# A six-stage decoder on one core: additions in halves, a later norm, another order of copies, and earlier router logits

## The edit

Stage 2: GpSimd adds sequences 0 and 1 of a group, then takes the former group's reciprocal deviation, then adds sequences 2 and 3; ACT's norm of the group in front moves from behind the third sequence to behind the fourth. Stage 0: the former group's transposition moves behind the products with the values, its copy on ACT to the end of the step, and the exponential of the second half behind the copy of the turned second half. Stage 4: 24 of the 28 early logits are made in three parts among the last sequences, and four before the last transposition's step. In stages 2 and 5 the choice of the two experts works on the shifted logits, beside ACT's exponential, with two passes fewer. At the end of all stages but the last nobody waits for the last store any more; the readers of those rows do.

```diff
...
 
 def all_stored(c, sp):
 
-    sp.wait_ge(c.y_stored, (c.n0 + NG) * 16 + 16)
+    if c.last:
+        sp.wait_ge(c.y_stored, (c.n0 + NG) * 16 + 16)
+
+
+def stored_before(c, engine):
+
+    engine.wait_ge(c.y_stored, (c.n0 + 1) * 16)
 
 
 def load_late(c, sp):
...
                 q = 2 * s + half
                 pe.wait_ge(normed, g * (2 * S) + (q + 1))
                 pe.wait_ge(probsT_copied, g * (2 * S) + (q + 1))
-                if s == TAIL - 1 and half == 1 and former and not c.last:
+                if s == TAIL and half == 1 and former and not c.last:
                     pe.wait_ge(c.yT_copied, g + n0 + 1)
                 for m in range(4):
                     last = pe.transpose(probsT_bank[half][:, m * P:(m + 1) * P], probs[:, q % 4, m, :],
...
                     if before:
                         transpose_probs(g, s - 1, 0, former)
                     project_next(0, 3)
-                    if s == TAIL and former:
-                        pe.wait_ge(probsT_copied, g * (2 * S) + 2 * (s - 1) + 2 if before else g * (2 * S) + 2)
-                        tail_pe(c, pe, g - 1 + n0, probsT_bank[1])
                     if before:
                         transpose_probs(g, s - 1, 1, former)
                     project_next(1, 4)
                     if before:
                         times_v(g, s - 1)
+                    if s == TAIL and former:
+                        pe.wait_ge(probsT_copied, g * (2 * S) + 2 * (s - 1) + 4 if before else g * (2 * S) + 2)
+                        tail_pe(c, pe, g - 1 + n0, probsT_bank[1])
                     project_next(5)
 
             def first():
...
                     copy_next(2)
                     if before:
                         copy_probsT(g, s - 1, 0)
+                    copy_next(0, 3)
+                    if before:
+                        copy_probsT(g, s - 1, 1)
                     if now:
                         exp(g, s, 1)
-                    copy_next(0, 3)
+                    copy_next(1, 4, 5)
                     if s == TAIL and former:
                         tail_act(c, act, g - 1 + n0, probsT_bank[1])
-                    if before:
-                        copy_probsT(g, s - 1, 1)
-                    copy_next(1, 4, 5)
 
             def first():
                 for ch in range(CH):
...
     FRONT = ["k", "q", "v"] if tempered else ["k", "v"]
     SIDE = [["k"], ["mlp0", "q"], ["mlp1", "mlp2", "mlp3"], ["v"]] if tempered else [[], ["k"], ["v"], []]
     BIASED, RESIDUAL, NORM, TAIL = ((2, 3), (3, 2), (3, 3), (3, 3)) if tempered else ((1, 2), (2, 0), (2, 1), (2, 3))
+    ROUTED = {(LAST, 1): range(0, c.early)} if tempered else \
+        {(LAST - 1, 1): range(0, 8), (LAST - 1, 2): range(8, 16), (LAST - 1, 3): range(16, 24), (LAST, 1): range(24, c.early)}
     sem, bank = c.sem, c.bank
     memory = ExitStack()
     sb = stage_memory(nc, memory)
...
 
             def add_bias(n):
                 rows = rows_of(c, n - n0)
+                stored_before(c, pool)
                 pool.tensor_tensor(rows, rows, w["bo"][:, :].unsqueeze(1).broadcast_to([P, G, P]),
                                    ALU.add).then_inc(xs_biased, 1)
 
...
                 for i, name in enumerate(FRONT):
                     project(0, name, i, i % 2)
 
-            def early_logits():
+            def early_logits(some):
 
                 pe.wait_ge(shift_done, B + 1)
-                pe.wait_ge(c.yT_copied, n0 + NG)
-                for b in range(c.early):
+                pe.wait_ge(c.yT_copied, n0 + some[-1] // G + 2)
+                for b in some:
                     pe.matmul(c.bank(0)[:, b * E:(b + 1) * E], c.xT_all[:, b * P:(b + 1) * P], c.router[:, :],
                               start=True, stop=True)
 
...
                         pe.wait_ge(outT_copied, at.at(j, TURN + 1) + 2 if values else B + 1)
                         if not values:
                             pe.wait_ge(c.yT_copied, n + 1)
-                        if at.k == LAST:
-                            early_logits()
                         tail_pe(c, pe, n, pv_bank)
+                    if (at.k, j) in ROUTED:
+                        early_logits(ROUTED[at.k, j])
 
             pe.wait_ge(zeros_set, 1)
             if not tempered:
...
         def spread(values):
             return values[:, :].unsqueeze(2).broadcast_to(wide)
 
-        def pick(values, out):
-
-            dve.tensor_reduce(best[:, :], values[:, :, :], X, ALU.max)
-            dve.drain()
-            dve.tensor_tensor(key[:, :, :], values[:, :, :], spread(best), ALU.is_equal)
-            dve.drain()
-            dve.tensor_tensor(key[:, :, :], key[:, :, :], order, ALU.mult)
-            dve.drain()
+        def first_of_equal(out):
+
             dve.tensor_reduce(best[:, :], key[:, :, :], X, ALU.max)
             dve.drain()
             dve.tensor_tensor(out[:, :, :], key[:, :, :], spread(best), ALU.is_equal)
             dve.drain()
 
+        shifted, w = self.shifted, self.w
         dve.wait_ge(self.logits_done, 1)
         dve.tensor_reduce(best[:, :], logits, X, ALU.max)
         dve.drain()
-        dve.tensor_tensor(self.shifted[:, :, :], logits, spread(best), ALU.subtract).then_inc(self.shift_done, 1)
+        dve.tensor_tensor(shifted[:, :, :], logits, spread(best), ALU.subtract).then_inc(self.shift_done, 1)
+        dve.drain()
+        dve.scalar_tensor_tensor(key[:, :, :], shifted[:, :, :], 0.0, order, ALU.is_equal, ALU.mult)
+        dve.drain()
+        first_of_equal(chosen)
+        dve.scalar_tensor_tensor(left[:, :, :], chosen[:, :, :], -3e38, shifted[:, :, :], ALU.mult, ALU.add)
+        dve.drain()
+        dve.tensor_reduce(best[:, :], left[:, :, :], X, ALU.max)
+        dve.drain()
+        dve.tensor_tensor(key[:, :, :], left[:, :, :], spread(best), ALU.is_equal)
+        dve.drain()
+        dve.tensor_tensor(key[:, :, :], key[:, :, :], order, ALU.mult)
         dve.wait_ge(self.exp_done, 1)
         dve.tensor_reduce(self.total[:, :], probs[:, :, :], X, ALU.add)
         dve.drain()
         dve.reciprocal(self.inverse[:, :], self.total[:, :])
+        first_of_equal(w)
+        dve.tensor_tensor(probs[:, :, :], probs[:, :, :], spread(self.inverse), ALU.mult)
+        dve.tensor_tensor(chosen[:, :, :], chosen[:, :, :], w[:, :, :], ALU.add)
         dve.drain()
-        dve.tensor_tensor(probs[:, :, :], probs[:, :, :], spread(self.inverse), ALU.mult)
-        dve.drain()
-        pick(probs, chosen)
-        dve.scalar_tensor_tensor(left[:, :, :], chosen[:, :, :], -2.0, probs[:, :, :], ALU.mult, ALU.add)
-        dve.drain()
-        pick(left, self.w)
-        dve.tensor_tensor(chosen[:, :, :], chosen[:, :, :], self.w[:, :, :], ALU.add)
-        dve.drain()
-        dve.tensor_tensor(self.w[:, :, :], probs[:, :, :], chosen[:, :, :], ALU.mult)
+        dve.tensor_tensor(w[:, :, :], probs[:, :, :], chosen[:, :, :], ALU.mult)
         dve.drain()
 
 
...
 
         @block.gpsimd
         def _(pool):
-            def add(g):
-                p = g % 2
-                pool.wait_ge(scaled_done, (g + 1) * G)
-                pool.tensor_tensor(scaled[:, p, :, 0:2, :], scaled[:, p, :, 0:2, :], scaled[:, p, :, 2:4, :], ALU.add)
+            def add(g, two):
+
+                p, some = g % 2, slice(two[0], two[-1] + 1)
+                pool.wait_ge(scaled_done, seq(g, two[-1]) + 1)
+                pool.tensor_tensor(scaled[:, p, some, 0:2, :], scaled[:, p, some, 0:2, :], scaled[:, p, some, 2:4, :], ALU.add)
                 pool.drain()
-                pool.tensor_tensor(scaled[:, p, :, 0, :], scaled[:, p, :, 0, :], scaled[:, p, :, 1, :], ALU.add)
+                pool.tensor_tensor(scaled[:, p, some, 0, :], scaled[:, p, some, 0, :], scaled[:, p, some, 1, :], ALU.add)
                 pool.drain()
-                pool.wait_ge(low_added, (g + 1) * G)
-                pool.tensor_tensor(rows[:, p, :, :], rows[:, p, :, :], scaled[:, p, :, 0, :], ALU.add)\
-                    .then_inc(c.resid_done, 1)
+                pool.wait_ge(low_added, seq(g, two[-1]) + 1)
+                last = pool.tensor_tensor(rows[:, p, some, :], rows[:, p, some, :], scaled[:, p, some, 0, :], ALU.add)
+                if two[-1] == G - 1:
+                    last.then_inc(c.resid_done, 1)
 
             for g in range(NG):
+                add(g, (0, 1))
                 if g > 0:
                     tail_pool(c, pool, g - 1 + n0, True)
-                add(g)
+                add(g, (2, 3))
+            pool.wait_ge(c.y_normed, NG - 2 + n0 + 1)
             tail_pool(c, pool, NG - 1 + n0, True)
 
         @block.tensor
...
                 b, p = seq(g, j), g % 2
                 if j == 0 and g >= 2:
                     act.wait_ge(c.y_normed, g - 2 + n0 + 1)
+                if j == 0 and g == NG - 1:
+                    stored_before(c, act)
                 act.activation(rows[:, p, j, :], c.x_all[:, b, :], ACT.Identity, bias=bias[:, b:b + 1]).then_inc(biased, 1)
```

(4 more changed lines are left out.)

## The computation

```python
x = _layernorm(x + causal_attention(x))              # stage 0: 16 heads, 64 wide
x = _layernorm(x + tempered_cross_attention(x, ctx)) # stage 1: 77 context tokens, 16 heads
x = _layernorm(x + linear_experts(x))                # stage 2: 8 linear experts, best 2
x = _layernorm(x + mamba(x))                         # stage 3: selective scan
x = _layernorm(x + cross_attention(ctx, x))          # stage 4
x = _layernorm(x + gated_experts(x))                 # stage 5: 8 gated experts, best 2

# the linear experts
probs = softmax(x @ router_w.T)
topk_vals, topk_idx = top_k(probs, 2)
topk_w = topk_vals / (topk_vals.sum(-1) + 1e-6)
out = sum over the two chosen e of (x @ expert_e + probs_e) * topk_w_e
```

## Where the time went without the edit

| stretch (us from the start) | work in it | PE busy | DVE busy | ACT busy | POOL busy | granted clock |
|---|---|---|---|---|---|---|
| 0 to 600 | stage 0, start of 1 | 510.14 | 343.73 | 304.36 | 152.56 | 0.96 |
| 600 to 893 | stage 1 | 222.19 | 218.58 | 222.73 | 193.50 | 0.76 |
| 893 to 1020 | stage 2 | 75.12 | 61.92 | 63.05 | 51.40 | 0.81 |
| 1020 to 1500 | stage 3 | 413.12 | 428.07 | 284.80 | 334.01 | 0.93 |
| 1500 to 1798 | end of 3, stage 4 | 241.49 | 241.92 | 158.22 | 177.38 | 0.90 |
| 1798 to 2057 | stage 5 | 239.18 | 166.00 | 113.82 | 94.84 | 0.95 |

### One profiled run, no edit

One profiled execution on the slowest core, in us unless ns is written; L12 is line 12 of the kernel. 1 busy time (PEld: TensorE's weight loads), 2 busy tenths in 40 slices (PEclk: granted clock), 3 DMA queues, 4 the chain that ended last, 5 costly groups with the idle time before them and its releaser, 6 DMA issues. The chain is left out here.

```text
span 2057.2 us, 32930 instructions
## 1 busy us (share of the span) xinstructions
PE 1701.2 (83%) x10810; PEld 1042.2 (51%) x10810; DVE 1460.2 (71%) x2147; ACT 1147.0 (56%) x1973; POOL 1003.7 (49%) x846
## 2 busy tenths in 40 slices
PE   6999999999657777776478898888975899889997
PEld 5777777777425555642223333333422566744443
DVE  3555665565499888344349999999995899666665
ACT  3555555555358887735465665566651567534444
POOL 1222222222237666714437777777675567424333
PEclk9999999999858786779789999999988899889999
DMA  4000000000000000000022101221021010000000
GB/s 143 11 12 15 10 15 10 10 15 11 12 7 4 18 8 11 6 11 21 21 83 82 68 29 79 87 87 67 26 87 46 12 39 27 17 1 11 5 10 15
DMA packets 30950, 64.32 MB, mean 31 GB/s; under 512 B 5319, under 2 KB 18068, under 8 KB 26644
## 3 DMA queue, kind: packets, MB, share of 16 engines
q1 hardware_dynamic: 30868, 63.26, 8.4%
HBM read 48.30 MB, written 2.36 MB: 25 GB/s over the span
## 5 line engine op out<-in xcount | busy, mean ns | idle before, releaser
L1769 POOL TENSOR_TENSOR m_state<-m_state,m_c_wide 128x512 f32<-128x512 f32 x256 | 335.1, 1333 | 133.9 <-DVE m_state L2036 133.9
L235 POOL TENSOR_TENSOR probs<-probs,row_inv 128x512 f32<-128x512 f32 x128 | 130.4, 1039 | 387.2 <-DVE row_inv L443 387.2
L2036 DVE TENSOR_TENSOR_SCAN m_state<-m_decay,psum 128x1024 f32<-128x1024 f32 x128 | 292.6, 2286 | 10.8
L1851 PE MATMUL psum<-m_state,w_ident 128*128 128x512 f32 x512 | 258.5, 627 | 9.6 <-POOL m_state L1769 9.1
L432 DVE TENSOR_REDUCE row_max<-psum 128x4 f32<-128x512 f32 x128 | 87.8, 686 | 201.8 <-PE psum L281 201.7
L1964 ACT ACTIVATE m_decay<-m_delta,m_minus_a 128x508 f32<-128x508 f32 x256 | 166.8, 709 | 112.8 <-DVE m_state L2036 76.2
L669 POOL TENSOR_TENSOR s_probs<-s_probs,s_row_inv 128x1232 f32<-128x1232 f32 x64 | 143.8, 2247 | 111.0 <-DVE s_row_inv L1025 110.9
L787 PE MATMUL psum<-w_ident,s_probs 128*77 128x128 f32 x1024 | 172.7, 313 | 25.6 <-POOL s_probs L669 14.4
L920 ACT ACTIVATE s_probsT<-psum 77x512 f32<-77x512 f32 x256 | 143.4, 588 | 58.0 <-PE psum L787 57.0
L787 PEld LDWEIGHTS psum<-w_ident,s_probs 128*77 128x77 f32 x1024 | 131.7, 168 | 77.8 <-issue 32.2
L376 ACT ACTIVATE probs<-probs 128x512 f32<-128x512 f32 x128 | 80.7, 631 | 155.4 <-DVE probs L434 155.4
(11 more groups left out here) (269 smaller groups left out, 3925.3 us busy)
## 6 DMA issues: line engine op xcount, KB each, us to landing
m_c_wide<-m_c_scratch SPq DMA_DIRECT2D x32, 1024.0 KB, 6.2
x_all<-ys SPq DMA_DIRECT2D x40, 256.0 KB, 2.3
ctxTs<-in_ctxT SPq DMA_DIRECT2D x16, 154.0 KB, 2.2
xTs<-in_xT SPq DMA_DIRECT2D x8, 256.0 KB, 2.7
xs<-in_x SPq DMA_DIRECT2D x8, 256.0 KB, 2.8
s_xT<-xT_all SPq DMA_DIRECT2D x8, 256.0 KB, 2.5
out<-ys SPq DMA_DIRECT2D x8, 256.0 KB, 2.3
w_f_w<-in_f_w SPq DMA_DIRECT2D x3, 512.0 KB
```

The source lines that it names most:

```text
L235: pool.tensor_tensor(probs[:, q % 4, :, :], probs[:, q % 4, :, :], row_inv[:, q % 4, :].unsqueeze(2).broadcast_to([P, 4, P]), ALU.mult).th ...
L1769: pool.tensor_tensor(state[:, k % R, i, :], state[:, k % R, i, :], c_wide[:, k // 2 * 2 + i, :], ALU.mult)\
L1851: last = pe.matmul(sum_bank[k % 2][:, :], c.w["ident"][:, :], state[:, k % R, i, :], start=False, stop=(k // 2 == NS // 2 - 1 and i == 1))
L2036: dve.tensor_tensor_scan(state[:, k % R, :, :].rearrange("p i c -> p (i c)"), decay[:, k % RD, :, :].rearrange("p i c -> p (i c)"), drive_ ...
```

## Forecast, written ahead of the run

Prediction: TensorE limits stage 0, a ring through GpSimd's addition limits stage 2, and logits delay the last transposition ahead of stage 5. Savings 28 + 27 + 3.5 + 3 + 1 = 62 us, a few taken off: 2002 us, range 1990 to 2020.

## Timing with the edit

Change in run time: -3.9%.

The changed kernel took 1979.09 us (median of 4 runs, 1976.62 to 1982.13) against 2059.88 us (4 runs, 2055.13 to 2062.99). The ratio is 0.961, with a 95% interval of 0.9587 to 0.9634. The profiled execution has a span of 1976.6 us at a mean granted clock of 0.914, 80.6 us shorter than the 2057.2 us of before.

A forecast was written before the change was run, and what follows sets the result against it.

The forecast's parts named there:

- the allowance for new waits: Whole kernel: a few us taken off the 62 us sum for new waits, giving 2002 us.
- the two choices of experts: Routing in stages 2 and 5: two passes fewer and no wait for the exponential save about 1.5 us each, 3 in all.
- the stretch ahead of stage 5: Logits before the last transposition: 6 us go, parts among the last sequences give back 2 to 3; 3.5 us counted.
- the 1 us counted for the stores at the stages' ends: Ends of stages: the end-of-stage stores were to save about 1 us.
- The term that failed: Stage 0, limited by TensorE: its idle waits for two ACT copies were to give 13 + 15 = 28 us.
- the cut from 25.4 to 15: Stage 0: of TensorE's 25.4 us wait for the turned probabilities, 15 go as the 0.6 us exponential leaves the copy's way.
- The other wait: Stage 0: TensorE's 13.1 us wait for the copy of the former group's transposition goes, its bank being needed a step later.
- the ring: Stage 2: norm, fourth sequence, GpSimd's addition, variance, power, next norm; 12.8 us a turn, six turns save 20 us.
- the last group: Stage 2: the last norm follows the one before by about 5 us and not 11.8, 7 us more saved.
- The period that was foretold: Stage 2 after the change: norm, one and a bit sequences, additions, products, scaling and handovers, about 9.5 us a turn.
- The sum of 62 us: Whole kernel: stage 0, stage 2, ahead of stage 5, routings and stores, 28 + 27 + 3.5 + 3 + 1.
- The way to the slower side: Stage 0: later exponential starves next transposition 1 us in 64 steps, 51 us lost, about 2078 us; chance of slower 0.02.

## Review

### Why the forecast of a gain was right and its size wrong

The main cause of the measured 80.8 us is that waits for ACT went in two places. In stage 0, TensorE no longer waits for copies that stood behind an exponential or in a borrowed bank: its idle time fell from 39.9 to 5.7 us and its loop from 504.9 to 467.4 us. In stage 2, ACT's norm no longer stands ahead of the fourth sequence: the period of a group fell from 12.9 to 9.4 us and the stage from 108.4 to 80.7 us. Five kernels with one part of the change each saved 32.0 us (exponential behind the copy), 9.6 us (transposition behind the products), 30.6 us (norm behind the fourth sequence), -4.9 us (additions in halves) and 12.3 us (all the rest), together 79.6 us. In stage 0 the parts add up (30.3 and 7.3 us against 37.5 in its loop). That the whole sum comes so near 80.8 is in part luck: in stage 2 the later norm alone gave 24.5 us and the halves alone cost 3.8, together 20.7, where both at once gave 27.7, and 6.1 of the 30.6 us lie outside stage 2.

The forecast was 58.7 us less (62 added up, a few taken off), some 22 us too little. Stage 0's loop is 9.5 us of that and its end 1.6; the allowance for new waits is 4, the two choices of experts 2.4, the stretch ahead of stage 5 1.0 and stage 2 0.7; the rest is spread between executions, in the main 2.7 us in stage 1 and 1.5 ahead of stage 0's first scores, less the 1 us counted for the stores at the stages' ends, of which no run shows anything.

**The term that failed is stage 0.** The mechanism was right and the size was not. The prediction counted 28 us there: all of the 13.1 us of one wait and 15 of the 25.4 us of the other. The loop gave 37.5 us and the stage's end 1.6 more. For the cut from 25.4 to 15 the prediction names only the size of the exponential, 0.6 us. But the exponential held the copy up by more than its own duration, because it first waited 0.25 us for DVE. A step of the loop before the change, and one of the same kind after it:

```profile
297.47 0.60 PE L292 MATMUL psum<-w_ident,probs 128*128 128x128 f32 x4
...
298.21 0.63 ACT L376 ACTIVATE probs<-probs 128x512 f32<-128x512 f32 x1 [0.25 <-DVE probs L434]
...
299.22 0.59 ACT L383 ACTIVATE probsT<-psum 128x512 f32<-128x512 f32 x1
...
299.86 1.09 PE L305 MATMUL psum<-probsT,v 128*64 128x128 f32 x16 [0.90 <-ACT probsT L383]
```

```profile
291.85 0.60 PE L298 MATMUL psum<-w_ident,probs 128*128 128x128 f32 x4
...
292.72 0.60 ACT L389 ACTIVATE probsT<-psum 128x512 f32<-128x512 f32 x1
...
293.37 1.09 PE L311 MATMUL psum<-probsT,v 128*64 128x128 f32 x16
```

The copy of the turned half began 1.75 us after TensorE had begun to turn it (297.47 to 299.22 us), and begins 0.87 us after it now (291.85 to 292.72 us). 0.88 us went, which is 0.63 + 0.25, and that is enough for nearly every wait: all but one before the change were of 0.9 us or less (one of 2.1 us). With the exponential moved alone, the wait for the copy in the loop fell from 22.5 to 1.6 us.

**The other wait was sized right only by sum.** The prediction gave the moved transposition its full 13.1 us. Moved alone, it took 7.3 us from the loop: TensorE's wait for the next copy rose from 22.5 to 29.1 us, because the long wait had covered it. The exponential alone took 6.2 of the 13.1 us as well. A wait that ends just ahead of another is no saving by itself; here both were removed and nothing was lost.

**In stage 2 the size was right by luck: the ring was wrong.** 27 us were predicted and 27.7 came: six turns lost 20.8 us for 20 predicted, the last group 5.7 for 7, and 1.1 came ahead of the first norm. But the prediction closed the ring, the chain of steps from one group's norm to the next one's, over GpSimd's addition, and took the 8.3 us from that addition to the norm from the last group; in the turn below they are 9.3 us (991.88 to 1001.18 us). In the trace of the kernel before the ring runs beside the addition, through ACT's bias of the fourth sequence, DVE, TensorE and DVE again:

```profile
988.38 1.65 ACT L1248 ACTIVATE ys<-e_rows,shift,rstd 128x128 f32<-128x128 f32 x4 [1.20 <-POOL shift L103]
...
990.92 2.66 DVE L1292 SCALAR_TENSOR_TENSOR e_rows<-psum,e_r_w,e_rows 128x128 f32<-128x128 f32 x8 [4.02 <-ACT e_rows L1233]
...
993.38 1.72 PE L1207 MATMUL psum<-w_e_experts,xT_all 128*128 128x512 f32 x2 [3.96 <-DVE e_rows L1292]
...
995.31 2.66 DVE L1292 SCALAR_TENSOR_TENSOR e_rows<-psum,e_r_w,e_rows 128x128 f32<-128x128 f32 x8 [1.72 <-PE psum L1207]
995.78 1.27 POOL L1191 TENSOR_TENSOR e_rows<-e_rows,e_scaled 128x512 f32<-128x512 f32 x1
...
998.06 0.87 DVE L1301 BATCH_NORM_STATS2 bn<-e_rows 128x6 f32<-128x128 f32 x4
```

GpSimd's last addition ends at 995.78 + 1.27 = 997.05 us, and the variance starts at 998.06 us, when DVE is through at 997.97. In all six turns the addition ended 0.5 to 1.7 us before the variance began. The norm held up the bias of the fourth sequence and with it DVE's additions, twice over. With the norm alone behind the fourth sequence the period was 9.4 us and the stage 83.9 us, so the halves were not needed for the ring. Alone, the halves made stage 2 3.8 us longer, 112.2 us: their first part then stands on GpSimd ahead of the power, which the ring needs. On top of the later norm they are worth 83.9 - 80.7 = 3.2 us, 2.2 of them at the last group, read from two traces and not from a timed pair.

The period that was foretold, 9.5 us, came out at 9.4, but not by its terms. It was added up from the norm, a bit more than one sequence on ACT, DVE's additions, TensorE's products (1.7 us) and their scaling (1.2 us). In the kernel after, the last two are not in the ring; the variance (1.6 us) and the power with the shift (1.4 us) are, and they are as long by chance:

```profile
915.41 1.65 ACT L1264 ACTIVATE ys<-e_rows,shift,rstd 128x128 f32<-128x128 f32 x4 [0.25 <-POOL shift L103]
...
918.94 2.79 DVE L1308 SCALAR_TENSOR_TENSOR e_rows<-psum,e_r_w,e_rows 128x128 f32<-128x128 f32 x8 [2.35 <-ACT e_rows L1249]
...
921.82 0.88 DVE L1317 BATCH_NORM_STATS2 bn<-e_rows 128x6 f32<-128x128 f32 x4
...
923.54 1.02 POOL L100 TENSOR_TENSOR rstd<-var_eps,w_minus_half 128x4 f32<-128x4 f32 x1 [0.61 <-DVE var_eps L1323]
```

**The faster clock in stage 2 came with it.** Over six turns of stage 2 TensorE was busy for 52.0 us before at a granted clock of 0.89, and 45.5 us after at 1.00, for the same 117 matmuls. TensorE stands in the old ring, so its slow matmuls lengthened it. In the kernel before, the pair of 512 columns that the ring waits for took 2.08 us behind an idle time of 4.42 us, and a pair 4 us later 1.02 us:

```profile
966.72 2.08 PE L1207 MATMUL psum<-w_e_experts,xT_all 128*128 128x512 f32 x2 [4.42 <-DVE e_rows L1292]
...
970.53 1.02 PE L1207 MATMUL psum<-w_e_experts,xT_all 128*128 128x512 f32 x2
```

Over the six turns the ring's pair took 1.54, 1.12, 2.07, 2.08, 2.08 and 1.72 us, 10.6 in all, and the turn with 1.12 us lasted 12.3 us where those with 2.07 and 2.08 lasted 13.2 to 13.5. At 1.12 us each it would be 6.7 us, so an estimate of the clock's share is 3.9 of the 20.8 us that the six turns lost. The prediction had no term for it. These are the two levels, 1.2 and 2.4 GHz. The Trainium skill, "TensorE: Matmul & The Clock Gate", Part 1, says that the array's clock is gated by its recent activity; the trace agrees: the slow pair follows the idle stretch of 4.42 us.

**The early logits and the choice of experts in stage 2 were sized well.** 3.5 us were predicted ahead of stage 5, and stage 4 up to the logits is 4.5 us shorter after, and 3.8 us in the kernel with only the rest of the change. The choice in stage 2 took 13.9 us before and 12.3 us after, for 1.5 predicted. Stage 5 gave 3.8 us and not 1.5; in the kernel with only the rest of the change it gave 4.4 us. Four kernels without those edits lie up to 1.6 us below the one before, so 2 to 4 us are theirs: about 2 the shorter choice, and the rest open.

**The sum of 62 us was cut by 4 us for new waits, and none came.** No stretch is longer after than before by more than 0.3 us. Stage 1 was 2.7 us shorter, but over the seven profiled kernels, none of which changes its loop, it lies anywhere between 331.9 and 337.8 us, so nothing is claimed for it.

**The way to the slower side did not happen.** It needed the later exponential to starve the next step's transposition. With the exponential alone moved, TensorE's waits list no such wait, and the kernel was 32 us faster.

### What to carry to other kernels

Where an engine is busy nearly all the time, its whole idle time in the stretch is a first bound on what a reordering can give (39.9 us here, and 37.5 came). What an instruction moved out of a copy's way gives back is the copy's change of start, which counts what the moved instruction itself waited for, and not only that instruction's own duration (0.88 us here, not 0.63). Close a ring by walking its trace from one norm to the next over what each step waited for: an engine whose work ends a microsecond before the ring's next step is not in it, and splitting its work then buys nothing and can cost, because the pieces can stand ahead of what the ring does need. Two waits in a row can cover each other (13.1 us removed gave 7.3), so test their removals one by one and together.

### What the runs showed of the hardware

A tiny DVE instruction, 128 x 4 elements, took 0.70 us instead of 0.16 us where a GpSimd addition of 128 x 256 elements had begun 0.06 us before it, and both ended within 0.02 us of each other (965.76 + 0.74 and 965.82 + 0.70 us). Where no such addition ran beside it, in the kernel before, all eight took 161 to 165 ns. The Trainium skill, "SBUF — State Buffer", section "Who interferes with whom", says that DVE and GpSimd share a pair of ports, which one instruction holds to its end, and names `tensor_scalar`, as this one is, among the DVE instructions that can take the pair if their operands allow it; the trace agrees with that, though no run here separated the ports from another cause.
